# Score matmuls of a fused attention and expert block as two 64-row tiles

**Profile.** How to read it: one execution, slowest core, us unless ns; L and a number is a source line. 1 busy time by engine, 2 the same in 40 slices (tenths; PEclk the granted TensorE clock), 3 DMA queues, 4 the chain that set the end, 5 groups by cost and what they waited for, 6 DMA issues and landing times.

```text
span 1515.0 us, 20694 instructions
## 1 busy us (share of the span) xinstructions
PE 1303.5 (86%) x6063; PEld 771.2 (51%) x6063; DVE 913.4 (60%) x2528; ACT 498.9 (33%) x879; POOL 314.6 (21%) x292
## 2 busy tenths in 40 slices
PE   1889988988898897888988998898889999788898
PEld 0444455555554454554654445545555445545566
DVE  1566656775567636876566555676556654577653
ACT  0333233334342233333433223333434213333252
POOL 4123222110123213111022222211112321221100
PEclk9999798899999779898999669888999967989899
DMA  4100001000100001000000000100010000010000
GB/s 131 36 8 4 4 8 32 8 8 1 37 8 4 5 1 35 12 8 1 15 23 8 4 4 8 32 8 8 1 37 8 4 4 1 12 28 15 1 1 14
DMA packets 33896, 22.17 MB, mean 15 GB/s; under 512 B 9200, under 2 KB 29424, under 8 KB 33776
## 3 DMA queue, kind: packets, MB, share of 16 engines
q1 hardware_dynamic: 33776, 20.70, 5.3%
HBM read 11.51 MB, written 2.36 MB: 9 GB/s over the span
## 4 chain that ended last, share of the span: by engine, by line
PE 57%; DVE 20%; issue 14%; POOL 3%; SPq 2%; ACT 2%; DMA 1%; DVEq 0%; POOLq 0%; ACTq 0%
PE psS L1174 13%; PE psS L1205 10%; DVE rmax L924 4%; PE psS L1263 4%; PE psS L1193 4%; PE psS L1269 4%; DVE tr L919 3%; PE psT L1217 3%; PE psG L1149 2%; PE psS L1244 2%; PE psG L1226 2%; DVE on L954 2%; PE psT L1188 2%; PE psS L1180 2%; DVE rd L949 2%
## 5 line engine op out<-in xcount | busy, mean ns | idle before, releaser
L1174 PE MATMUL psS<-qd,kst 128*128 128x512 f32 x512 | 330.8, 733 | 16.4 <-DVE qd L932 6.3
L1205 PEld LDWEIGHTS psS<-vb,pr 128*128 128x128 f32 x2048 | 270.7, 210 | 51.5 <-issue 28.2
L625 POOL TENSOR_TENSOR dd<-heads_eq,m 64x512 bf16<-64x512 bf16 x128 | 132.6, 1036 | 758.6 <-DVE m L942 758.6
L919 DVE STREAM_TRANSPOSE tr<-psS 128x512 f32<-128x512 f32 x256 | 183.2, 716 | 157.4 <-PE psS L1180 71.8
L1205 PE MATMUL psS<-vb,pr 128*128 128x36 f32 x2048 | 272.5, 293 | 4.0 <-ACT pr L711 3.8
L722 ACT ACTIVATE o<-psT 64x128 f32<-64x128 f32 x256 | 68.8, 269 | 500.3 <-PE psT L1217 497.2
L924 DVE TENSOR_REDUCE rmax<-tr 128x32 f32<-128x1024 f32 x128 | 156.1, 1220 | 4.4
L711 ACT ACTIVATE pr<-psS 128x1024 f32<-128x1024 f32 x128 | 131.1, 1025 | 27.0 <-PE psS L1193 25.0
L1069 DVE SCALAR_TENSOR_TENSOR acc<-psS,wsel,acc 128x128 f32<-128x128 f32 x252 | 70.8, 344 | 103.1 <-PE psS L1269 103.0
L1269 PEld LDWEIGHTS psS<-e,eht 128*128 128x128 f32 x1008 | 120.9, 193 | 22.6 <-issue 21.0
L1174 PEld LDWEIGHTS psS<-qd,kst 128*128 128x128 f32 x512 | 90.3, 219 | 65.3 <-issue 50.7
(11 more groups left out here) (171 smaller groups left out, 1421.4 us busy)
## 6 DMA issues: line engine op xcount, KB each, us to landing
qd<-qt SPq DMA_DIRECT2D x160, 32.0 KB, 2.0
xt<-in_x SPq DMA_DIRECT2D x9, 256.0 KB, 3.1
ct<-in_ctx SPq DMA_DIRECT2D x9, 256.0 KB, 3.4
pm_int<-in_mask_Bx1x1xS_if SPq DMA_DIRECT2D x9, 256.0 KB, 3.6
out<-acc SPq DMA_DIRECT2D x9, 256.0 KB, 2.3
qd<-qt SPq DMA_DIRECT2D x96, 16.0 KB, 1.8
e<-in_L_ffn_fw SPq DMA_DIRECT2D x1, 1024.0 KB, 5.8
w<-in_L_xattn_ff_w SPq DMA_DIRECT2D x2, 256.0 KB, 5.0
```

The costliest lines, as they stand in the source:

```text
L625: pool.tensor_tensor(out=dd[:, n % 2, :].rearrange("p (c q) -> p c q", q=32), in0=heads_eq[:, :].unsqueeze(2).broadcast_to([64, 16, 32]), ...
L919: dve.transpose(tr[:, 512 * c:512 * c + 512], psS[n % NSLOT][:, 512 * c:512 * c + 512])\
L1174: last = pe.matmul(dst, kst[k % 2][:, b, :, :].rearrange("p g k -> p (g k)"), qd[k % 2][:, :, S * b:S * b + S], start=True, stop=a > 1)
L1205: last = pe.matmul(psS[n % NSLOT][:, VB * c + 36 * t:VB * c + 36 * t + 36], pr[:, n % 2, c, P * t:P * t + P], vb[k % 3][:, 2 * i + c, :, 2 ...
```

**Old kernel.**

| what | value |
|---|---|
| median of 3 runs | 1525.15 us (1507.64 to 1537.11) |
| profiled execution, span | 1515.0 us (its own time is not listed apart from the three runs) |
| TensorE matmul busy | 1303.5 us, 86% |
| TensorE weight loads busy | 771.2 us, 51% |
| VectorE busy | 913.4 us, 60% |
| ScalarE busy | 498.9 us, 33% |
| GpSimd busy | 314.6 us, 21% |
| chain that ended last | PE 57%, DVE 20%, issue 14%, POOL 3% |
| mean granted TensorE clock | 0.886 |

**Task.**

```python
def _mha(xq, xkv, wq, bq, wk, bk, wv, bv, wo, bo, mask):       # 16 heads, D_K = 8
    q, k, v = (heads(_linear(...)) for ...)
    scores = jnp.einsum('bhqd,bhkd->bhqk', q, k) / math.sqrt(D_K)
    if mask is not None:
        scores = jnp.where(mask == 0, NEG, scores)
    attn = jax.nn.softmax(scores, axis=-1)
    return _linear(merge(jnp.einsum('bhqk,bhkd->bhqd', attn, v)), wo, bo)

x = _layernorm(x + _mha(x, x, ..., causal_mask), g1, b1)
x = _layernorm(x + _mha(x, encoder_output, ..., padding_mask), g2, b2)
x = _layernorm(x + feed_forward(x), g3, b3)
# second layer, on n1 = _ln(x):
scores = jnp.einsum('mbhtk,mbhsk->mbhts', q, kk) / jnp.sqrt(jnp.float32(KD))   # m = 0, 1
ctx = jnp.einsum('mbhts,mbhsk->mbthk', jax.nn.softmax(scores, axis=-1), v)
x = x + sum_m probs_m * (ctx_m @ wo_m + bo_m);  x = x + top-2 of 8 experts(_ln(x))
```

**Patch.** The 128 rows of a score matmul are treated as two row tiles of 64. Rows 0 to 63 hold the first four column blocks and rows 64 to 127 the last four, so `qd` needs only four column blocks (`NJJ`) instead of eight. Row tile `r` writes bank `r` of the pair's tile, and batch `c` has columns `256 c` to `256 c + 255` of each bank. The mask operands exist on both halves of the partitions, and the mask matmuls are split in the same way. VectorE no longer transposes after the first batch: both transposes follow the second. The value matmul reads the probabilities at their new place.

```diff
-        qd = sbs("qd", [P, HALF, T])
+        qd = sbs("qd", [P, NJJ, T])
...
-                    sp.dma_start(qd[k % 2][r, j, c], qt[k % 2][r, c]).then_inc(qd_in[k % 2].sem, 16)
+                    sp.dma_start(qd[k % 2][r, j % NJJ, c], qt[k % 2][r, c]).then_inc(qd_in[k % 2].sem, 16)
...
             def S_(it, c, n):          # VectorE
-                dve.wait_ge(*done(it, scored, 2 * n + c + 1))
                 if c == 0:
-                    dve.wait_ge(*done(it, maxed, n))
-                dve.transpose(tr[:, 512 * c:512 * c + 512], psS[n % NSLOT][:, 512 * c:512 * c + 512])\
-                    .then_inc(turned.sem, 1)
-                if c == 1:
-                    dve.wait_ge(*done(it, turned, 2 * n + 2))
-                    dve.wait_ge(*done(it, max_t, n - 1))
-                    dve.tensor_reduce(rmax[:, n % 2, :], ...)
+                    return
+                dve.wait_ge(*done(it, scored, 2 * n + 2))
+                dve.wait_ge(*done(it, maxed, n))
+                for r in range(2):
+                    dve.transpose(tr[:, 512 * r:512 * r + 512], psS[n % NSLOT][:, 512 * r:512 * r + 512])\
+                        .then_inc(turned.sem, 1)
+                dve.wait_ge(*done(it, turned, 2 * n + 2))
+                dve.wait_ge(*done(it, max_t, n - 1))
+                dve.tensor_reduce(rmax[:, n % 2, :], ...)
...
                 b = 2 * i + c          # TensorE, S_
-                dst = psS[n % NSLOT][:, 512 * c:512 * c + 512]
-                last = pe.matmul(dst, kst[k % 2][:, b, :, :].rearrange("p g k -> p (g k)"),
-                                 qd[k % 2][:, :, S * b:S * b + S], start=True, stop=a > 1)
-                if a == 0:
-                    last = pe.matmul(dst, eye_bf[:, :, :].rearrange("p g k -> p (g k)"),
-                                     mask_t[:, :].unsqueeze(1).broadcast_to([S, HALF, S]), start=False, stop=True)
-                if a == 1:
-                    last = pe.matmul(dst, pm_bias[s][:, b, :, :].rearrange("p g k -> p (g k)"), ones_row[:, :],
-                                     start=False, stop=True)
+                for r in range(2):
+
+                    rows = slice(S * r, S * r + S)
+                    dst = psS[n % NSLOT][:, 512 * r + 256 * c:512 * r + 256 * c + 256]
+                    last = pe.matmul(dst, kst[k % 2][rows, b, :, :].rearrange("p g k -> p (g k)"),
+                                     qd[k % 2][rows, :, S * b:S * b + S], start=c == 0, stop=a > 1,
+                                     skip_group_check=True)
+                for r in range(2):
+                    rows = slice(S * r, S * r + S)
+                    dst = psS[n % NSLOT][:, 512 * r + 256 * c:512 * r + 256 * c + 256]
+                    if a == 0:
+                        last = pe.matmul(dst, eye_bf[rows, :, :].rearrange("p g k -> p (g k)"),
+                                         mask_t[rows, :].unsqueeze(1).broadcast_to([S, NJJ, S]), start=False,
+                                         stop=True, skip_group_check=True)
+                    if a == 1:
+                        last = pe.matmul(dst, pm_bias[s][:, b, :, :].rearrange("p g k -> p (g k)"),
+                                         ones_row[:, 0:256], start=False, stop=True, skip_group_check=True)
                 last.then_inc(scored.sem, 1)
...
-                                         pr[:, n % 2, c, P * t:P * t + P],
+                                         pr[:, n % 2, t // 2, 256 * c + P * (t % 2):256 * c + P * (t % 2) + P],
```

More of the change, by code:

```diff
@@ L43 @@
 POOL_CST = 8 + NS + 3 + 4 + 2 * 3 + 4 + 4 + 2 + 2
-DVE_CST = 23 + NA + 1
+DVE_CST = 26 + NA + 1
 GENERAL = [f"G{i}" for i in range(7 - 2 * NSLOT)]
@@ L283, in build @@
         ones = sb("ones", [P, P])
-        eye_bf = sb("eye_bf", [S, 2, S], BF16)
+        eye_bf = sb("eye_bf", [P, 2, S], BF16)
         ones_row = sb("ones_row", [1, T], BF16)
@@ L299, in build @@
         by_8 = sb("by_8", [P, H])
-        col_of = sb("col_of", [P, HALF])
+        col_of = sb("col_of", [P, NJJ])
         bv_col, bv = sb("bv_col", [P, NA]), sb("bv", [P, NA, D])
@@ L320, in build @@
         q_diag = sb("q_diag", [S, S])
-        mask_t = sb("mask_t", [S, S], BF16)
+        mask_t = sb("mask_t", [P, S], BF16)
         q_any = sb("q_any", [P, T])
@@ L616, in spread_ @@
                 pool.wait_ge(*done(it, scored, 2 * NPAIR * (k - 1)))
-                pool.tensor_tensor(out=qd[k % 2][:, :, c], in0=qt[k % 2][:, c].unsqueeze(1).broadcast_to([P, HALF, P]),
-                                 in1=col_of[:, :].unsqueeze(2).broadcast_to([P, HALF, P]), op=MUL)\
+                pool.tensor_tensor(out=qd[k % 2][:, :, c], in0=qt[k % 2][:, c].unsqueeze(1).broadcast_to([P, NJJ, P]),
+                                 in1=col_of[:, :].unsqueeze(2).broadcast_to([P, NJJ, P]), op=MUL)\
                     .then_inc(qd_second.sem, 1)
@@ L778, in _ @@
             for gg in range(2):
-                dve.tensor_copy(eye_bf[:, gg, :], ident[0:S, 0:S]).then_inc(dve_cst.sem, 1)
+                for r in (slice(0, S), slice(S, P)):
+                    dve.tensor_copy(eye_bf[r, gg, :], ident[r, r]).then_inc(dve_cst.sem, 1)
             dve.tensor_copy(perm_q.rearrange("p (j g d) -> p g j d", g=2, d=DK),
@@ L788, in _ @@
                 .then_inc(dve_cst.sem, 1)
-            dve.tensor_reduce(col_of[:, :], by_8[:, :].rearrange("p (j g) -> p j g", g=2), axis=AX.X, op=ADD)\
+            dve.tensor_reduce(col_of[:, :], by_8[:, :].rearrange("p (r j g) -> p j r g", r=2, g=2), axis=AX.XY, op=ADD)\
                 .then_inc(dve_cst.sem, 1)
@@ L793, in _ @@
             dve.tensor_scalar(m_open[:, :], m_int[:, :], 0.0, None, ALU.not_equal).then_inc(dve_cst.sem, 1)
-            dve.wait_ge(dve_cst.sem, 9)
+            dve.wait_ge(dve_cst.sem, 11)
             dve.tensor_reduce(q_open[:, :], m_open[:, :], axis=AX.X, op=ALU.max).then_inc(dve_cst.sem, 1)
-            dve.wait_ge(dve_cst.sem, 10)
+            dve.wait_ge(dve_cst.sem, 12)
             dve.tensor_scalar(q_diag[:, :], ident[0:S, 0:S], q_open[:, 0:1], None, MUL).then_inc(dve_cst.sem, 1)
@@ L805, in _ @@
             dve.wait_ge(pe_cst.sem, 1)
-            dve.tensor_scalar(mask_t[:, :], psG[0:S, 0:S], 1.0, -MASKED, SUB, MUL).then_inc(dve_cst.sem, 1)
+            for r in (slice(0, S), slice(S, P)):
+                dve.tensor_scalar(mask_t[r, :], psG[0:S, 0:S], 1.0, -MASKED, SUB, MUL).then_inc(dve_cst.sem, 1)
             dve.wait_ge(pe_cst.sem, 3)
@@ L914, in S_ @@
             def S_(it, c, n):
-                dve.wait_ge(*done(it, scored, 2 * n + c + 1))
                 if c == 0:
-                    dve.wait_ge(*done(it, maxed, n))
-                dve.transpose(tr[:, 512 * c:512 * c + 512], psS[n % NSLOT][:, 512 * c:512 * c + 512])\
-                    .then_inc(turned.sem, 1)
-                if c == 1:
-                    dve.wait_ge(*done(it, turned, 2 * n + 2))
-                    dve.wait_ge(*done(it, max_t, n - 1))
-                    dve.tensor_reduce(rmax[:, n % 2, :], tr[:, :].rearrange("p (c k) -> p c k", k=32), axis=AX.X,
-                                      op=ALU.max).then_inc(maxed.sem, 1)
+                    return
[6 more added lines that the diff above has]
+                dve.wait_ge(*done(it, max_t, n - 1))
+                dve.tensor_reduce(rmax[:, n % 2, :], tr[:, :].rearrange("p (c k) -> p c k", k=32), axis=AX.X,
+                                  op=ALU.max).then_inc(maxed.sem, 1)
             def spread_(it, s, a):
@@ L931, in spread_ @@
                 dve.wait_ge(*done(it, scored, 2 * NPAIR * (k - 1)))
-                dve.tensor_tensor(out=qd[k % 2][:, :, c], in0=qt[k % 2][:, c].unsqueeze(1).broadcast_to([P, HALF, P]),
-                                 in1=col_of[:, :].unsqueeze(2).broadcast_to([P, HALF, P]), op=MUL)\
+                dve.tensor_tensor(out=qd[k % 2][:, :, c], in0=qt[k % 2][:, c].unsqueeze(1).broadcast_to([P, NJJ, P]),
+                                 in1=col_of[:, :].unsqueeze(2).broadcast_to([P, NJJ, P]), op=MUL)\
                     .then_inc(qd_first.sem, 1)
@@ L1092, in _ @@
             uses = step_uses
-            pe.wait_ge(dve_cst.sem, 11)
+            pe.wait_ge(dve_cst.sem, 13)
             pe.wait_ge(pool_cst.sem, POOL_CST)
@@ L1100, in _ @@
                 .then_inc(pe_cst.sem, 1)
-            pe.wait_ge(dve_cst.sem, 20)
+            pe.wait_ge(dve_cst.sem, 23)
             pe.matmul(psG[:, :], perm_o, raw[:, 2, :, :].rearrange("p a n -> p (a n)"), start=True, stop=True)\
```

**After the run.** Slower: a run takes 10.0% more time than it did.

The changed kernel takes 1674.03 us (median of four runs, 1666.93 to 1675.25) where the kernel before takes 1530.12 us beside it: 1.1003 times as long, 95% interval 1.093 to 1.1075.

The account below looks back on a forecast made before the run. TensorE was taken as bound by its own order and, at each pair's end, by VectorE. 1525 - 49 + 15 + 45 gave about 1536, less some 6 for mask matmuls: 1530 us, range 1475 to 1585.

Parts of the forecast that it names:

- 49 (score passes): Score matmuls in the attention loop: overlapping row tiles save a quarter of their 197 us on the chain, about 49 us.
- 15 (weight loads and row changes): TensorE: more, shorter weight loads and changes between 64-row and 128-row operation take back 15 us.
- 45 (late transposes): End of each pair: VectorE's first transpose, no longer hidden, delays TensorE 0.72 us in 110 pairs; 40 to 79, taken as 45.
- 6 (mask matmuls): Mask matmuls in the causal cores: they also halve, which takes some 6 us off.
- Three half-length steps where there were four: Score passes of a batch: same-tile passes stay in order, so overlap leaves three half-length steps of four, saving about 49 us.
- Strongest way to the other side: full overlap, 1467 us: Score passes halve, saving about 98 us; late transposes cost 40: about 1467 us. Faster by over 2% was given 0.26.

**Why the prediction was wrong.**

**The main cause.** The changed kernel took 1.1003 times as long because TensorE's granted clock fell, from a mean of 0.886 to 0.706. With the two levels that the trace shows, 2.4 and 1.2 GHz, that is 345 us at the lower one before (twice 0.114, of 1515.0 us) and 984 us after (twice 0.294, of 1673.3). A pair's time goes here from one transpose of the maxima on TensorE to the next. Over the 29 pairs of sequences that lie at 2.4 GHz before and at 1.2 GHz after, the mean time of a pair went from 7.04 to 9.81 us. By that, 639 us more at the lower level are worth about 180 us, an estimate; the spans differ by 158.3. At 2.4 GHz in both kernels nothing was lost: over 13 such pairs the mean was 7.57 us before and 7.33 after. With one more matmul on constants behind each pair's value matmuls, in both kernels, 33 such pairs took 8.26 us before and 7.97 after, where the whole kernels took 1515.63 and 1674.94 to 1729.11 us.

**Both halves of the change bring the clock down, each by itself.** With the late transposes alone, on 128-row matmuls, the kernel took 1655.78 us at a clock of 0.813. With the row tiles and one transpose early, as before the change, it took 1674.14 us at 0.699. With both, 1674.03. The parts do not add. With the late transposes alone and a matmul on constants in TensorE's wait, more work, the clock was 0.966 and the time 1537.83 us. Of the 131 us that the late transposes cost alone, about 50 are the wait itself, by pairs at one clock (0.39 us more over 34 pairs at 2.4 GHz in both traces), and the other 81 went with the clock. For the row tiles the clock is the cause, too, though it could not be given back in full: the pairs are shorter at 2.4 GHz (by 0.41 us over 14 pairs with the row tiles and one transpose early), and filler ahead of the score matmuls raised the clock from 0.706 to 0.817 and made the changed kernel 1622.74 us in spite of more work. But filler behind the value matmuls left it at 1675 to 1729 us with clocks of 0.816 to 0.781, so no run brought the row tiles back to the full clock.

**The step that failed.** The prediction summed 1525 - 49 (score passes) + 15 (weight loads and row changes) + 45 (late transposes) - 6 (mask matmuls) with all durations at the mix of clocks of the kernel before. It put what the change does to the clock at nothing, without a reason, although the profile showed that mean at 0.886, and 0.88 inside the first fifteen attention pairs. That step is where the 144 us above the forecast went. The terms themselves were near: at 2.4 GHz in both traces the row tiles with one transpose early save 0.41 us in 14 pairs, which would be 52 us over 128 where the sum has 40 (49 + 6 - 15), and the late transposes alone cost about 50 us where it has 45. Both are estimates from the pairs at one clock, the first a rough one, as the 14 pairs are of few kinds.

**"Three half-length steps where there were four."** This count of the passes of two overlapping tiles was a little cautious. In the batch looked at, the four starts lie at 0, 7, 320 and 327 ns in the trace, two tiles side by side and then two again, and the four passes take 0.70 us where the kernel before needed 1.02. The overlap is not full: in the kernel before two passes start 432 ns apart, and half of that would be 216, not 320. In 59 of the 256 batches, such as those that run into the shift matmuls, the four passes don't pair up in this way. "TensorEngine Tiling (Array Packing)" of the Trainium skill says under Key Properties that tiles execute in parallel; the trace of that batch agrees, with those starts.

**"The late transposes cost 45 us."** The direct part was right, in kind and in size: in a pair at 2.4 GHz with late transposes alone, TensorE waited 0.76 us instead of 0.16 before it transposed the maxima, this wait in sum grew by 50.6 us, and about 50 us is what the pairs at one clock give. What was missed is that the clock falls with such short waits, from 0.886 to 0.813, and comes back when a matmul on constants fills them: the late transposes alone cost 131 us. "TensorE: Matmul & The Clock Gate" of the Trainium skill says under What's actually happening that activity releases the throttle, which fits this half of the change (0.966 with the wait filled). It does not fit the other half, the row tiles, by busy time: with all score matmuls on one 64-row tile, in a single execution, TensorE was busy for 94% of the span and its clock was 0.634, the lowest of all.

**"Strongest way to the other side: full overlap, 1467 us."** This took the passes to halve, without a loss elsewhere. Most batches did overlap (0.70 us for 1.02 where the clock was 2.4 GHz), and the time rose all the same, because of the clock.

**Open.** What in a 64-row matmul leads to the lower clock is not settled: it is not the overlap, since without it the clock was lower still (0.634), and not the number of matmuls, since as many of the same length on 128 rows, with late transposes too, ran at 0.785. What work, and where, would hold the full clock beside row tiles was not found. Whether the matmul on constants behind the value matmuls keeps the clock up because it fills a wait, or because it is more work of 128 rows, was not told apart: it raised the clock of the kernel before as well, from 0.886 to 0.965. An early transpose of the true scores under row tiles was not tried, as each bank is then still being written by TensorE.

**What to carry to other kernels.**

When TensorE's granted clock already moves between its two levels in the profile before, ask of each change what it does to the clock before adding up durations; a shorter matmul or a wait of 0.6 us more can cost more than it saves or adds by itself (here 131 us for late transposes, of which about 50 are the wait; and 148 us lost by row tiles that save 0.41 us a pair at the full clock). Compare the same piece of work at the same clock in both traces first: if it is no longer there, the loss is the clock. Matmuls on constants in a wait are a cheap test of that, and the same filler on the kernel before is the control, with the filler's own cost in mind, which differs with the wait that it finds (0.57 us a pair there, 0.30 with late transposes).

**What was not expected of the hardware.**

- TensorE with all score matmuls on one tile of 64 rows, in a single execution: busy for 179.67 of 180.80 us through fifteen pairs, at a mean clock of 0.53.
- One matmul overtook another. In the changed kernel a score pass starts at 468.00, before the second of two shift matmuls at 468.21, which stands ahead of it in TensorE's program. The shift matmuls read rows 0 to 63, and one of the two score tiles rows 64 to 127; that the early pass is of that tile is an inference, as the trace doesn't name the rows.
- Extra work of 128 rows that is thrown away can pay for itself: with one such matmul per pair the kernel before kept its time (0.9987), at a clock of 0.965 instead of 0.886.
